# Sums of squares on ScalarE, running and full-width maxima, and a last division in pairs in a four-layer graph network

### What does this kernel compute?

```python
for layer in (L0, L1, L2, L3):
    h = maximum(layernorm(x), 0)
    x = x + layer(h, adj)
# L0: z = where(adj > 0, (h@Ws) @ (h@Wt).T, NEG);  softmax(z) @ (h@Wc)
# L1: four heads of 32: softmax(where(adj, q@k.T / sqrt(32), -inf)) @ v, then @ Wo.T + bo
# L2: h = h * node_weights + node_bias + h          (per node)
#     h = layernorm(h @ W) * gamma + beta           (the layer's values, and its residual)
#     s1, s2 = h @ a1, h @ a2
#     e = leaky_relu(s1[:, None] + s2[None, :], 0.2)
#     elu(softmax(where(adj > 0, e, NEG)) @ h + h)
# L3: h = h @ W;  the same attention with leaky_relu and softmax, no residual and no elu
```

### What was edited?

- `shifted_rows`: the centring of layer 2's first half (subtract the mean from four tiles) goes from VectorE to ScalarE, with a negated mean made first.
- `value_root`: the variance of layer 2's values is taken as a sum of squares on ScalarE, tile by tile, in place of VectorE's `bn_stats` and `bn_aggr` (`value_stats`, removed, with its call); VectorE signals each tile of values.
- `neighbour_maxima` and `shifts`: the maximum over the second 512 keys starts from that over the first, so the combining pass goes. In layer 3's second half one instruction covers all 1024 keys (`wide`), which needs the two score banks side by side (banks 3 and 4).
- The last half of layer 3 accumulates in banks 7 and 3, two tiles in each. TensorE signals each tile of the last plane, VectorE divides in pairs (`last_rows`), and SyncE stores each pair.

Left out of the diff are declarations, the waits that change with the counts, and the branches that call the new functions.

```diff
@@ -47,6 +47,7 @@
 ACC_BANK = 5
 ACC1_BANK = 5
 SPARE_BANK = 5
+LAST_BANKS = (7, 3)
 FLOOR = -6.0e7
 VW = D + 1
 LAG = 3
@@ -78,6 +79,11 @@
 def block_of(u, j):
 
     return j // 2 if u < HEADS else 1
+
+
+def wide(layer, hf):
+
+    return layer == 3 and hf == 1
 
 
 def part_of(s):
@@ -192,7 +198,8 @@
         put(("Z", layer, s), ("EXP", layer, s))
 
     for layer in (2, 3):
-        g = [[[("G", layer, hf, t, kh) for t in range(HT)] for kh in range(2)] for hf in range(2)]
+        g = [[[("G", layer, hf, t, kh) for t in range(HT) if kh == 1 or not wide(layer, hf)]
+              for kh in range(2)] for hf in range(2)]
         spare = {2: 3, 3: 4}[layer]
         open_first = [("MB", layer, 0), ("MB", layer, 1), ("CA", layer)]
         if layer == 2:
@@ -212,7 +219,7 @@
                 step(3, s)
             put(("SC", 3, 1), ("MC", 3, 3), ("SV", 3, 1))
             put(("SB", 3, 1), ("AV", 3, 0), ("AV", 3, 1), ("V", 3, 1), ("SA", 3, 1), *g[0][1])
-        left = g[1][1] if layer == 2 else g[1][0] + g[1][1]
+        left = g[1][1]
         put(("MB", layer, 4), ("MB", layer, 5), ("WARM", 5 if layer == 2 else 0, spare), ("C", layer, 1))
         if layer == 3:
             step(3, 3)
@@ -224,15 +231,15 @@
         step(layer, 4)
         if layer == 3:
             put(("FD", 3))
-        put(("MC", layer, 6), *left[1:3])
+        put(("MC", layer, 6), *(left[1:3] if layer == 2 else left[1:2]))
         step(layer, 5)
-        put(("AV", layer, 4), ("MC", layer, 7), *(left[3:] if layer == 2 else left[3:6]))
+        put(("AV", layer, 4), ("MC", layer, 7), *(left[3:] if layer == 2 else left[2:3]))
         if layer == 2:
             put(("C", 2, 2))
         step(layer, 6)
         put(("MB", layer, 8), ("AV", layer, 5))
         if layer == 3:
-            put(("MB", 3, 9), *left[6:], ("C", 3, 2))
+            put(("MB", 3, 9), *left[3:], ("C", 3, 2))
         put(("CB", layer, 2), ("CP", layer))
         step(layer, 7)
         put(("AV", layer, 6))
@@ -267,7 +274,7 @@
 
 
 HELD_BANK = {("QK", 0, 1, 0): 3, ("QK", 0, 1, 1): 4, ("WO", 1): 7,
-             ("SB", 2, 0): 4, ("SB", 2, 1): 7, ("SB", 3, 0): 3, ("T", 3, 1): 7, ("SB", 3, 1): 7, ("CP", 2): 4, ("CP", 3): 4}
+             ("SB", 2, 0): 4, ("SB", 2, 1): 7, ("SB", 3, 0): 3, ("T", 3, 1): 7, ("SB", 3, 1): 4, ("CP", 2): 4, ("CP", 3): 4}
 ROTATED = [item for item in WORK if item not in HELD_BANK]
 
 
@@ -295,6 +302,11 @@
     if n < 3:
         return (ACC_BANK if hf == 0 else ACC_BANK + 2), n * VW
     return ACC_BANK + 1, hf * VW
+
+
+def last_place(n):
+
+    return (LAST_BANKS[n // 2], n % 2 * VW)
 
 
 def tiles_of(hf):
...
@@ -539,9 +553,15 @@
                 stack(i, hf, low_r[i][hf], (2,) if i == 0 else (1,))
 
             def store(hf):
-                sp.wait_ge(x_out, 5 + hf)
-                sp.dma_start(out.rearrange("(t p) d -> p t d", p=P)[:, tiles_of(hf)], x_sb[:, tiles_of(hf)])\
-                    .then_inc(out_done, 16)
+                rows = out.rearrange("(t p) d -> p t d", p=P)
+                if hf == 0:
+                    sp.wait_ge(x_out, 5)
+                    sp.dma_start(rows[:, tiles_of(0)], x_sb[:, tiles_of(0)]).then_inc(out_done, 16)
+                    return
+                for pair in range(2):
+                    tiles = slice(HT + 2 * pair, HT + 2 * pair + 2)
+                    sp.wait_ge(x_out, 6 + pair)
+                    sp.dma_start(rows[:, tiles], x_sb[:, tiles]).then_inc(out_done, 16)
 
             for kind, *at in SCHEDULE:
                 if kind == "QP":
...
@@ -833,18 +853,28 @@
                     pe.wait_ge(hp_s, 2)
                 if s == FIRST:
                     pe.wait_ge(first_faded, layer - 1)
-                if s == T:
-                    pe.wait_ge(g_done, nth("G", layer, 1, HT - 1, 1))
+                if s == T and layer == 2:
+                    pe.wait_ge(g_done, nth("G", 2, 1, HT - 1, 1))
+                if s == T and layer == 3:
+                    pe.wait_ge(c_ready, nth("C", 3, 2))
+                    pe.wait_ge(h_ready, nth("T", 3, 1))
                 pe.wait_ge(p_done, nth("EXP", layer, s) - nth("EXP", 2, 0) + 1)
                 values = v2 if layer == 2 else v3
                 for n in range(HT):
-                    if hf == 1 and kt == 0 and n == 3:
-                        pe.wait_ge(tile3_out, 2 * layer - 1)
-                    bk, col = acc_place(hf, n)
-                    first = kt == 0 and n in (0, 3) and not (hf == 1 and n == 3)
+                    if hf == 1 and layer == 3:
+                        bk, col = last_place(n)
+                        first = kt == 0 and n % 2 == 0
+                    else:
+                        if hf == 1 and kt == 0 and n == 3:
+                            pe.wait_ge(tile3_out, 3)
+                        bk, col = acc_place(hf, n)
+                        first = kt == 0 and n in (0, 3) and not (hf == 1 and n == 3)
                     last = pe.matmul(bank[:, bk, col:col + VW], p_gat[:, s % 4, tile_cols(n)], values[:, kt],
                                      start=first, stop=(kt == T - 1), skip_group_check=True)
-                last.then_inc(av_done, 1)
+                    if layer == 3 and s == 2 * T - 1:
+                        last.then_inc(tile_sums, 1)
+                if layer == 2 or s < 2 * T - 1:
+                    last.then_inc(av_done, 1)
 
             pe.wait_ge(idents, 1)
             for _ in range(WARM_UP):
@@ -925,9 +955,23 @@
                 act.wait_ge(log_s, nth("LN", layer, hf))
                 act.activation(rstd[:, hf], log_var[:, hf], ACT.Exp, scale=-0.5).then_inc(rstd_ready, 1)
 
+            def shifted_rows(hf):
+
+                act.wait_ge(var_ready, nth("LN", 2, hf))
+                act.activation(neg_mean[:], mean_var[:, hf, :, 0], ACT.Copy, scale=-1.0).then_inc(neg_mean_s, 1)
+                act.wait_ge(neg_mean_s, 1)
+                for n in range(HT):
+                    t = hf * HT + n
+                    act.activation(hn[:, t], x_sb[:, t], ACT.Identity, bias=neg_mean[:, n:n + 1]).then_inc(ln_ready, 1)
+
             def value_root(hf):
-                act.wait_ge(var2_ready, hf + 1)
-                act.activation(log_var[:, hf], mean_var[:, hf, :, 1], ACT.Ln, bias=eps[:, 0:1]).then_inc(log2_s, 1)
+
+                for n in range(HT):
+                    act.wait_ge(raw_ready, HT * hf + n + 1)
+                    last = act.activation(squares[:, n], raw[:, hf * HT + n], ACT.Square, accum_out=square_sum[:, hf, n:n + 1])
+                last.then_inc(squared, 1)
+                act.wait_ge(squared, hf + 1)
+                act.activation(log_var[:, hf], square_sum[:, hf], ACT.Ln, scale=1.0 / D, bias=eps[:, 0:1]).then_inc(log2_s, 1)
                 act.wait_ge(log2_s, hf + 1)
                 act.activation(rstd[:, hf], log_var[:, hf], ACT.Exp, scale=-0.5).then_inc(rstd2_ready, 1)
 
@@ -1072,6 +1116,8 @@
                     rectify(*at)
                 elif kind == "RT":
                     inverse_root(*at)
+                elif kind == "NR" and tuple(at) == (2, 0):
+                    shifted_rows(0)
                 elif kind == "LN2":
                     value_root(*at)
                 elif kind == "QK":
...
@@ -1254,9 +1290,8 @@
                 dve.wait_ge(gate_s, hf + 1)
                 for n in range(HT):
                     t = hf * HT + n
-                    last = dve.scalar_tensor_tensor(out=raw[:, t], in0=bk[:, tile_cols(n)], scalar=gate[:, t:t + 1],
-                                                    in1=shifted[:, t], op0=ALU.mult, op1=ALU.add)
-                last.then_inc(raw_ready, 1)
+                    dve.scalar_tensor_tensor(out=raw[:, t], in0=bk[:, tile_cols(n)], scalar=gate[:, t:t + 1],
+                                             in1=shifted[:, t], op0=ALU.mult, op1=ALU.add).then_inc(raw_ready, 1)
 
             def make_mask(k):
                 dve.wait_ge(adj_in[k], 16)
@@ -1298,6 +1333,27 @@
                         last.then_inc(tile3_out, 1)
                 return last
 
+            def last_rows():
+
+                def invert(pair):
+                    dve.wait_ge(tile_sums, 2 * pair + 2)
+                    bk, col = last_place(2 * pair)
+                    dens = bank[:, bk, 0:2 * VW].rearrange("p (t c) -> p t c", t=2)[:, :, D:VW]
+                    dve.reciprocal(rec[:, 2 * pair:2 * pair + 2].unsqueeze(2), dens).then_inc(tile_rec, 1)
+
+                def add(n):
+                    dve.wait_ge(tile_rec, n // 2 + 1)
+                    bk, col = last_place(n)
+                    return dve.scalar_tensor_tensor(out=x_sb[:, HT + n], in0=bank[:, bk, col:col + D], scalar=rec[:, n:n + 1],
+                                                    in1=x_sb[:, HT + n], op0=ALU.mult, op1=ALU.add)
+
+                invert(0)
+                add(0)
+                invert(1)
+                add(1).then_inc(x_out, 1)
+                add(2)
+                add(3).then_inc(x_out, 1)
+
             def add_rows(layer, hf):
```

(56 more changed lines are left out.)

### What does the profiler show before the change?

The page is one execution under the profiler, slowest core; times in us unless marked ns, Lnnn a source line. Parts: engine busy times, 40 slices in busy tenths (PEclk is TensorE's granted clock), DMA queues, the critical chain, the costliest instruction groups (busy, mean ns, idle before and its releaser), DMA issues.

```text
span 226.3 us, 5081 instructions; the slowest of 8 cores (224.8 to 226.3 us)
## 1 busy us (share of the span) xinstructions
PE 188.8 (83%) x1787; PEld 134.3 (59%) x1813; DVE 178.4 (79%) x533; ACT 114.1 (50%) x205; POOL 80.0 (35%) x76
## 2 busy tenths in 40 slices
PE   6775897979688888998999869999866989788792
PEld 6442664656443544555656438577745978587792
DVE  2689799396585777989885997679999978989952
ACT  2365665336036656875363434833465652745460
POOL 8210111102106384674958464754040420000260
PEclk9999999999999999999999997999999999999998
DMA  4899200001401102000000000000000000000011
GB/s 115 231 332 287 38 0 3 0 3 37 104 3 36 38 0 70 3 1 3 0 4 3 0 0 3 1 3 0 4 0 0 3 0 1 3 0 0 3 48 46
DMA packets 7896, 8.07 MB, mean 36 GB/s; under 512 B 1472, under 2 KB 6848, under 8 KB 7872
## 3 DMA queue, kind: packets, MB, share of 16 engines
q1 hardware_dynamic: 7872, 7.75, 11.8%
HBM read 5.65 MB, written 0.52 MB: 27 GB/s over the span
## 4 chain that ended last, share of the span: by engine, by line
PE 43%; DVE 25%; issue 13%; ACT 6%; POOL 6%; DMA 4%; SPq 2%; DVEq 0%; ACTq 0%; POOLq 0%
PE bank L845 8%; DVE junk L1275 7%; POOL p_lo L1477 4%; PE bank L619 4%; PE bank L663 3%; PE bank L662 3%; DVE junk_g L1348 2%; PE bank L714 2%; PE bank L812 2%; PE bank L596 2%; DMA x_sb<-in_x 2%; DVE p_lo L1281 2%; PE bank L571 2%; PE bank L630 2%; DVE stats L1122 2%
## 5 line engine op out<-in xcount | busy, mean ns | idle before, releaser
L1477 POOL TENSOR_TENSOR p_lo<-p 128x1024 f16<-128x1024 f32 (+1 forms) x29 | 52.0, 1800 | 56.0 <-ACT p L976 55.9
L976 ACT ACTIVATE p<-bank 128x1024 f32<-128x1024 f32 (+1 forms) x48 | 42.0, 879 | 27.9 <-PE bank L663 17.0
L845 PE MATMUL bank<-v,adj_sb 128*128 128x129 f32 x256 | 33.2, 280 | 2.7 <-ACT adj_sb L1017 1.6
L1275 DVE CUSTOM_DVE_ANT_0 junk<-bank,mask_a,mx 128x512 bf16<-128x512 f32 x40 | 29.1, 748 | 5.2 <-PE bank L619 3.7
L1275 DVE CUSTOM_DVE_ANT_0 junk<-bank,mask_a 128x512 bf16<-128x512 f32 x40 | 27.0, 687 | 7.6 <-PE bank L619 6.4
L845 PEld LDWEIGHTS bank<-v,adj_sb 128*128 128x128 f32 x256 | 30.5, 192 | 3.8 <-issue 3.6
L1017 ACT ACTIVATE adj_sb<-adj_sb,s_col 128x512 f32<-128x512 f32 x32 | 22.2, 718 | 12.3 <-DVE adj_sb L1391 9.7
L663 PE MATMUL bank<-st_q,st_k 97*128 97x512 f16 x64 | 24.5, 382 | 1.7 <-issue 1.0
L619 PE MATMUL bank<-st_k,st_q 96*128 96x512 f16 x64 | 23.2, 381 | 3.0 <-DMA st_q<-low_r 1.7
L1501 POOL TENSOR_TENSOR adj_sb<-adj_sb,mask_t 128x512 f32<-128x512 f32 x7 | 8.0, 1158 | 42.6 <-DVE adj_sb L1391 42.6
L1391 DVE SCALAR_TENSOR_TENSOR adj_sb<-adj_sb,s_fall,bank 128x512 f32<-128x512 f32 x32 | 22.4, 742 | 0.8 <-PE bank L812 0.4
(11 more groups left out here) (171 smaller groups left out, 367.6 us busy)
## 6 DMA issues: line engine op xcount, KB each, us to landing
adj_sb<-in_adj SPq DMA_DIRECT2D x8, 512.0 KB, 11.7
x_sb<-in_x SPq DMA_DIRECT2D x2, 256.0 KB, 4.0
st_k<-high_r SPq DMA_DIRECT2D x4, 128.0 KB, 3.1
st_q<-high_r SPq DMA_DIRECT2D x4, 128.0 KB, 3.4
out<-x_sb SPq DMA_DIRECT2D x2, 256.0 KB, 2.5
w_v<-in_v SPq DMA_DIRECT2D x4, 64.0 KB, 7.1
st_k<-low_r SPq DMA_DIRECT2D x2, 128.0 KB, 3.2
st_q<-low_r SPq DMA_DIRECT2D x2, 128.0 KB, 2.9
```

Source lines behind the costliest of these rows:

```text
L845: last = pe.matmul(bank[:, bk, col:col + VW], p_gat[:, s % 4, tile_cols(n)], values[:, kt], start=first, stop=(kt == T - 1), skip_group_ch ...
L976: act.activation(p32[:, at, 0:width], flat, ACT.Exp, scale=scale).then_inc(exp_done, 1)
L1275: dve.tensor_tensor_reduce(junk[:, nth("S1", layer, u, t, kh) % WK], bk, mask_a[:, hf * HT + t, cols_of(kh)], 1.0, least, ALU.add, ALU.max ...
L1477: pool.tensor_tensor(p_lo[:, at, cols], p32[:, at, cols], p_hi[:, at, cols], ALU.subtract)\
```

### What were the times without the change?

| | |
|---|---|
| time, median of 3 (us) | 228.34 (228.16 to 231.33) |
| the profiled execution's own time (us) | 228.06 |
| its span on the slowest core (us) | 226.3 (cores 224.8 to 226.3) |
| PE / DVE / ACT / POOL busy (us) | 188.8 / 178.4 / 114.1 / 80.0 |
| chain that ended last | PE 43%, DVE 25%, issue 13%, ACT 6%, POOL 6%, DMA 4% |
| neighbour maxima, 128x512, without / maxima started from a found value | mean 685 ns x32 / 748 ns x40 (queries of layers 0 and 1; 687 ns without) |
| reading the accumulator after each maximum | 0.08 us |
| store of one half, issue to landing | 256 KB, 2.5 us |

### Faster or slower?

The kernel now needs 1.6% less time.

| | before | changed |
|---|---|---|
| time, median (us) | 228.26 | 225.34 |
| ratio, 95% interval | | 0.984 (0.9803 to 0.9876) |
| profiled execution: time / span of the slowest core (us) | 228.06 / 226.3 | 224.88 / 222.8 |
| spans of the cores (us) | 224.8 to 226.3 | 221.4 to 222.8 |

The account below looks back on a forecast made before the run. The prediction took the change to act at four places, none bounded by one engine alone. Gains of 1.0 + 0.8 + 0.5 + 0.4 = 2.7 us take 228.3 to 225.6 us, range 223.9 to 227.4 us.

Parts of the forecast that it names:

- squares on ScalarE take back half of it: End of layer 1: four sums of squares, about 1.3 us, take back about half of about 2 us, leaving 1.0 us gained.
- Second half's variance: Layer 2's second half: the variance leaves the path; gain at most 0.9 us by TensorE's 0.93 us wait, counted 0.8 us.
- Running maxima neutral: Maxima started from a found value: about 0.06 us more on each of four, one 0.16 us combining pass saved; nothing in sum.
- Full-width maxima: Layer 3: saves four accumulator reads of 0.08 us and one combining pass on a packed VectorE; 0.5 us gained.
- The end in pairs: Kernel end: half the divisions start two products earlier, last row about 0.3 us sooner, second store half as large; 0.4 us.
- the first, the full-width and the end term: Predicted gains at the end of layer 1 (1.0 us), layer 3's full-width maxima (0.5 us) and the kernel's end (0.4 us).
- The way to the other side: Layers 1 and 2: ScalarE's squares delay exponentials, by 1.5 us in layer 1; all given back, 229.5 us; no separate chance.

### Why was the prediction right, and which of its steps were wrong?

I forecast 225.6 us (223.9 to 227.4), and 225.34 us was measured, at a ratio of 0.984 to before (0.9803 to 0.9876). The number holds, but the sum behind it does not, and that it comes so close is in part luck. On core 7, where the clock was least disturbed, the stretches that the change acts on are 5.0 us shorter, not 2.7 us. Three others are 1.0 us longer (0.3, 0.4 and 0.3 us; the first of these lies within what the cores of one kernel differ by), and on half of the cores the clock falls in a new place and takes 1.3 to 1.8 us more.

**Main cause.** The largest part is the move of layer 2's first centring (four 128x128 subtractions) from VectorE to ScalarE, out of the way of GpSimd. With that move alone put back, the kernel took 229.42 us, 0.9992 of the time before: the whole gain is gone. VectorE's four passes took 2.99 us there because they ran into GpSimd's subtractions, which were busy from 132.64 us for 3.74 us while the passes ran from 133.87 us. With those GpSimd passes cut to 16 columns, the same four passes took 0.87 us and the kernel 225.52 us, though the centring was still on VectorE. ScalarE does them in 1.28 us beside the full GpSimd passes. By this, the Trainium skill (SBUF — State Buffer, "Who interferes with whom") agrees with the trace: it says that VectorE and GpSimd share a pair of ports, that a VectorE `tensor_scalar` can need the pair for itself, and that ScalarE waits for nobody.

What I did not count is TensorE's clock. Behind the four VectorE passes TensorE stood idle for 1.46 us. In the kernel before, the clock then fell to 0.5 of full speed, its 1.2 GHz level, for 3.4 us on four of eight cores; with the centring put back it fell on all eight; without that wait it fell there on none of the 48 cores of six kernels. Where it fell before the change, the end of layer 1 (from the statistics of layer 2's input to layer 2's first shift) took 25.8 to 26.0 us instead of 25.2 us. The changed kernel takes 23.4 us, so the place gave 1.8 us, and 2.4 to 2.6 us where the clock had fallen.

**The step that failed: squares on ScalarE take back half of it.** I had put 1.3 us of squares between exponentials that follow each other closely, taken them off a gain of about 2 us, and counted 1.0 us for this place. The transposes did end 2.0 us earlier, but the place gave 1.8 us. With the first half's variance put back on VectorE, the stretch got only 0.23 us shorter and the kernel took 225.64 us. ScalarE had been idle there before too (0.66 us on core 7, until VectorE's statistics were ready), since its logarithm stands ahead of the next exponential in its order. The squares fill a wait instead of adding work to a packed engine. They do so only while ScalarE waits there. With the centring back on VectorE and the clock low, the distance from the exponential ahead of the squares to the next was 2.66 us on core 7; before the change, on cores with the low clock, it was 1.40 or 1.67 us, so there the squares cost 1.0 to 1.3 us. That is why putting the centring back cost 3.4 us (26.8 against 23.4 us), more than the move had brought.

**Second half's variance: right.** I said 0.8 us, bounded by TensorE's own wait of 0.93 us. Put back on VectorE, it cost 0.79 us (11.66 against 10.87 us), and the kernel took 227.18 us, at a ratio of 0.9894 to before.

**Running maxima neutral: a little off.** Started from a found value, a 128x512 maximum takes 0.75 instead of 0.69 us, four times 0.06 us, and one combining pass of 0.16 us with its gap goes. In layer 3's second half, the kernel that took its maxima in halves differs from the kernel before in just this, and from the second to the third shift of layer 3 it took 8.98 instead of 8.93 us. Between the second shifts of layers 2 and 3, where two such groups lie, the changed kernel is 0.32 us slower. By its rows 0.07 and 0.14 us of that lie in the parts with the two groups; the other 0.11 us is a later first score of layer 3, whose cause was not tried.

**Full-width maxima: right in kind, half in size.** I counted 0.5 us for four accumulator reads and a combining pass, on a VectorE that I took to be packed. Between those two shifts it was 1.02 us, and with halves put back it returned (8.98 against 7.91 us). The rest is a wait of VectorE of 0.42 us for a plane from TensorE, with the read of 0.08 us ahead of it: the longer pass (1.22 instead of 0.69 us) covers both.

**The end in pairs: right in kind, half in size.** I counted 0.4 us; with the divisions and the store undivided again, 0.8 us came back. The last division ends 0.45 us earlier, where I had 0.3 us, and the part behind it, with the store, takes 0.4 to 0.5 us less on most cores (2.3 against 2.7 or 2.8 us), which I had put at 0.1 us.

**What was missing: the new tiles moved the others.** The change declares 1072 bytes per partition of new tiles (1088 with padding) ahead of the ones that layer 1 stacks its queries and keys in. Their addresses, multiples of 256 bytes before, lie 64 bytes past one after it. The last copy then lands 0.4 to 0.6 us later (3.8 or 3.9 against 3.2 to 3.4 us after its issue), TensorE waits 2.2 instead of 1.7 us, and the stretch from layer 0's last divisions to the statistics of layer 2's input grows from 68.8 to 69.2 us on core 7; on four of eight cores the clock falls at or behind the wait and it takes 70.6 to 71.0 us. With only the declarations moved to the end, the wait was 1.6 to 1.8 us on all cores, the stretch 68.7 to 68.9 us, no core had the low clock there, and the kernel took 224.33 us. The low clock in this place was seen on 31 of 48 cores in the profiles of the six kernels with shifted tiles (the changed one and the five variants of it that kept its declarations), and on none of the 16 cores of the two without. That shows the cause to be the addresses; whether the source or the target of the copies matters was not tried, nor any other shift. The Trainium skill (DMA: Bandwidth & Descriptors, "How a descriptor splits into AXI transactions") says that the first transaction of a descriptor that does not start at a multiple of 256 bytes begins at the boundary below it, at the price of bytes fetched for nothing; the later landing agrees with it, but no run here shows transactions.

So the first, the full-width and the end term were too small by 0.8, 0.5 and 0.5 to 0.7 us, and the loss of 0.4 us, with 1.3 to 1.8 us more on half of the cores, stood nowhere in the sum. The slowest core sets the time, and the slowest cores were those with the low clock: their spans were 222.6 to 222.8 us, the others' 221.4 to 221.5 us. The way to the other side that I named, ScalarE's squares giving everything back, did not come: they cost 0.23 us. Its 229.5 us was not the sum of its terms either, as all given back is 228.3 us.

One thing stays open. The clock also fell between 161 and 172 us, on two of eight cores before the change, on none in the changed kernel's profile, and on 12 of 48 in the profiles of the six variants; it cost 0.8 to 1.3 us there. What brings it about was not tried, so part of the difference between any two times here may be this.

### What carries over to other kernels?

Where VectorE and GpSimd both work on on-chip memory, compare the slowest instruction of a group with its fastest (here 1.93 us against 0.27 us) before counting its mean. Four passes that cost 0.9 us alone cost over 3 us here, as TensorE waited behind them, and moving them to ScalarE got all of that back. Work put on an engine is to be priced against what that engine waits for in its own order, not against its distance between instructions. And declare new tiles behind those that transfers use, or in sizes that keep their addresses, and compare stretches that the change does not touch: that is where such a loss shows.

### What did the runs show of the hardware?

- 64 bytes of shift in the addresses made the last of six copies within on-chip memory, 128 KB each, land in 3.8 or 3.9 instead of 3.2 to 3.4 us.
- An idle time of TensorE of 2.1 to 2.9 us, 2.2 us on most, was followed by half the clock on 31 of 48 cores in one place, one of 1.6 to 1.8 us on 0 of 16. In another place an idle time of 1.46 us was followed by it on four of eight cores before the change and on all eight with the centring put back. The fall cost 0.6 to 0.8 us there before the change, and 1.3 to 1.8 us in the first place in the changed kernel.
- Even an operation on 128x8 elements on VectorE (the sum of two score columns) took 0.99 us while GpSimd was in a pass, against 0.17 us otherwise.
- Half a store (128 KB instead of 256 KB) brought the end 0.4 to 0.5 us closer to its last division.
